# Graph attention and mixture of experts: raw x turned for the first blocks, mean taken out of W, W1 in four loads, new orders

### What does this kernel compute?

```python
def gnn(h, adj, W, a, gamma, beta):              # h = layernorm(x), 128 x 128 a graph
    Wh = h @ W
    s1, s2 = Wh @ a[:128, 0], Wh @ a[128:, 0]
    e = s1[:, :, None] + s2[:, None, :]
    e = where(e > 0, e, 0.2 * e);  e = where(adj > 0, e, -9e15)
    hp = softmax(e, axis=2) @ Wh
    return gelu((hp - mean(hp)) / sqrt(var(hp) + 1e-5) * gamma + beta)

def ffn(xn0, gamma, beta, Wr, br, W1, b1, W2, b2):   # 8 experts, 128 -> 256 -> 128
    xn = (xn0 - mean) * rsqrt(var + 1e-5) * gamma + beta
    w = softmax of the two largest of (xn @ Wr + br), 0 for the other experts
    return sum over e of w[e] * (gelu(xn @ W1[e] + b1[e]) @ W2[e] + b2[e])

x = x + gnn(layernorm(x), adj, ...)
x = x + ffn(layernorm(x), ...)
```

### What was edited?

For blocks 0 and 1 TensorE turns raw x as soon as it is loaded, and multiplies it ahead of softmax by one matrix of 130 columns: W with each row's mean over the inputs taken out (by a product with I - 1/128), and W a. ScalarE scales the result by 1/std (the values) and VectorE gives the node scores; normalise, and the product after softmax of blocks 0 and 1, fall away (probT times the values is h). W a comes from TensorE instead of VectorE. Scores of blocks 0 and 1 are built negated with their row minimum (`tensor_tensor_reduce`). Epsilon goes into a ninth number of each row's statistics, which saves a GpSimd operation before the root. gamma and beta of the attention are loaded as one row by the ScalarE queue and spread by TensorE; W1 is loaded and awaited in four parts; the split of b2 goes from VectorE to GpSimd. The last expert writes its three graphs to three banks, each awaited alone. `warm` becomes a transpose, 96 of them instead of 5, and all four lists are new.

```diff
 "PE":
-  node_scores.0 scores.0 node_scores.1 warm.0 probT.0 scores.1 mix.0 project.0 probT.1 mix.1 turn_rows.0
-  warm.0 warm.0 project.1 ffn_norm.0 warm.0 warm.0 logits.0 up.0.0 up.0.1 up.0.2 scores.2 up.0.3 down.0.0
+  (10 warm) node_scores.0 turn_W.0 (3 warm) W_a.0 (2 warm) mix.0 (3 warm) gnn_rows.0 scores.0 node_scores.1
+  (20 warm) probT.0 (6 warm) project.0 mix.1 scores.1 (24 warm) turn_rows.0 (3 warm) ffn_norm.0 (5 warm)
+  probT.1 (6 warm) logits.0 (14 warm) project.1 up.0.0 up.0.1 down.0.0 up.0.2 gatesT.0 down.0.1 bias_term.0
 "ACT":
-  node_scores.0 softmax.0 node_scores.1 split_W1_hi.0 split_W1_hi.1 split_W1_hi.2 split_W1_hi.3 probT.0 mix.0
-  softmax.1 probT.1 affine.0 turn_rows.0 mix.1 ffn_norm.0 up.0.0 up.0.1 up.0.2 affine.1 up.0.3 gatesT.0 up.0.4
+  node_scores.0 turn_W.0 W_a.0 scores.0 mix.0 gnn_rows.0 softmax.0 split_W1_hi.0 probT.0 node_scores.1
+  split_W1_hi.1 split_W1_hi.2 affine.0 scores.1 split_W1_hi.3 softmax.1 ffn_norm.0 probT.1 turn_rows.0
+  mix.1 up.0.0 up.0.1 up.0.2 gatesT.0 affine.1 up.0.3 up.0.4 up.0.5 up.0.6 up.0.7 ffn_norm.1 softmax.2
 "DVE":
-  norm_stats.0 normalise.0 W_a.0 norm_stats.1 mask.0 scores.0 normalise.1 mask.1 probT.0 split_W1_lo.0
-  split_b2.0 scores.1 project.0 affine.0 norm_stats.2 probT.1 mask.2 ffn_stats.0 normalise.2 ffn_norm.0
-  project.1 node_scores.2 logits.0 affine.1 gates.0 ffn_stats.1 bias_term.0 down.0.0 down.0.1 ffn_norm.1
+  norm_stats.0 mask.0 node_scores.0 mask.1 scores.0 norm_stats.1 probT.0 split_W1_lo.0 project.0
+  node_scores.1 affine.0 split_W1_lo.1 ffn_stats.0 scores.1 ffn_norm.0 norm_stats.2 probT.1 logits.0
+  norm_stats.3 project.1 gates.0 affine.1 normalise.2 bias_term.0 down.0.0 down.0.1 ffn_stats.1 down.0.2
 "POOL":
-  norm_stats.0 norm_stats.1 split_W1_lo.1 split_W1_lo.2 split_W1_lo.3 project.0 split_b2.0 norm_stats.2
+  norm_stats.0 norm_stats.1 project.0 ffn_stats.0 split_W1_lo.2 split_W1_lo.3 logits.0 ffn_norm.0
+  split_b2.0 project.1 norm_stats.2 norm_stats.3 affine.1 normalise.2 ffn_stats.1 ffn_norm.1 normalise.3
...
-            sp.dma_start(W1_sb[:, :, :], W1.rearrange("e k h -> k e h")).then_inc(W1_loaded, 16)
-            sp.dma_start(gnn_gamma_sb[:, :], gnn_gamma.partition_broadcast(128)).then_inc(gnn_loaded, 16)
-            sp.dma_start(gnn_beta_sb[:, :], gnn_beta.partition_broadcast(128)).then_inc(gnn_loaded, 16)
+            for part in range(W1_PARTS):
+                sp.dma_start(W1_sb[:, rows_of, :], W1v[:, rows_of, :]).then_inc(W1_loaded[part], 16)
...
+            scalar.dma_start(gnn_rows[:, 0, :], gnn_gamma.unsqueeze(0)).then_inc(gnn_loaded, 16)
+            scalar.dma_start(gnn_rows[:, 1, :], gnn_beta.unsqueeze(0)).then_inc(gnn_loaded, 16)
...
+                if stage == "scores" and b < EARLY_BLOCKS:          # ScalarE
+                    for j in range(n):
+                        ins = a.activation(mask[q][:, j, :], mask[q][:, j, :], ACT.Identity, bias=s12[q][:, 0, j:j + 1])
...
+                    if b < EARLY_BLOCKS:                            # ScalarE, mix
+                        for j in range(n):
+                            ins = a.activation(mixT[q][:, j, :], bank_c[:, j * VW:j * VW + D], ACT.Copy,
+                                               scale=rstd_a[q][:, j:j + 1])
...
-                        v.tensor_tensor(mask[q][:, 0:n, :], score_bank[b][:, 0:n * N].rearrange("p (g n) -> p g n", g=n),
-                                        mask[q][:, 0:n, :], ALU.add).then_inc(a_masked, 1)
+                        for j, s12_rows in enumerate(in_bank(score_bank[b], n)):
+                            ins = v.tensor_tensor_reduce(mask[q][:, j, :], s12_rows, mask[q][:, j, :], -1.0, HUGE,
+                                                         ALU.add, ALU.min, row_min[q][:, j:j + 1])
...
                 if stage == "warm":
-                    t.matmul(hid_bank[NHB - 1][:, 0:128], ident[:, :], ident[:, :], start=True, stop=True)
+                    t.transpose(hid_bank[2][:, 0:128], ident[:, :], ident[:, :])
+                if stage == "turn_W":
+                    t.transpose(hid_bank[0][:, 0:2], a_rows[:, :], ident[0:2, 0:2])
+                    t.matmul(hid_bank[0][:, 2:2 + D], W_sb[:, :], centre[:, :], start=True, stop=True)
+                    t.matmul(hid_bank[0][:, 2 + D:2 + 2 * D], centre[:, :], W_sb[:, :], start=True, stop=True)
...
                 if stage == "node_scores":
-                    pe.wait_ge(a_norm, b + 1)
-                    transposes(score_bank[b], [x_norm[q][:, j, :] for j in range(n)]).then_inc(a_xT, 1)
+                    pe.wait_ge(x_loaded[b], 16)
+                    transposes(turn_bank[b], [x_in[b][:, j, :] for j in range(n)]).then_inc(a_xT, 1)
...
+                if stage == "mix" and b < EARLY_BLOCKS:
+                    for j in range(n):
+                        ins = t.matmul(bank_c[:, j * VW:(j + 1) * VW], xT[b][:, j, :], values_rhs,
+                                       start=True, stop=True)
...
+                        lhsT, rhs = (probT[q][:, j, :], mixT[q][:, j, :]) if b < EARLY_BLOCKS else (mixT[q][:, j, :], W_sb[:, :])
+                        ins = t.matmul(bank_b[:, j * D:(j + 1) * D], lhsT, rhs, start=True, stop=True)
...
+                    if last:                                        # DVE, expert 7 of block 4, graph by graph
+                        dve.wait_ge(last_rows, j + 1)
+                    y = last_banks[j] if last else y_bank[e % NYB]
```

More of the change, by code:

```diff
@@ L24 @@
 EPS = 1e-5
+HUGE = 3e38
 NEG = -9e15
@@ L51 @@
[L51 to L55, removed]
@@ L56 @@
-        down.4.4 down.4.5 down.4.6 down.4.7
+        warm.0 warm.0 warm.0 warm.0 warm.0 warm.0 warm.0 warm.0 warm.0 warm.0 node_scores.0 turn_W.0 warm.0
+        warm.0 warm.0 W_a.0 warm.0 warm.0 mix.0 warm.0 warm.0 warm.0 gnn_rows.0 scores.0 node_scores.1 warm.0
+        warm.0 warm.0 warm.0 warm.0 warm.0 warm.0 warm.0 warm.0 warm.0 warm.0 warm.0 warm.0 warm.0 warm.0
+        warm.0 warm.0 warm.0 warm.0 warm.0 probT.0 warm.0 warm.0 warm.0 warm.0 warm.0 warm.0 project.0 mix.1
+        scores.1 warm.0 warm.0 warm.0 warm.0 warm.0 warm.0 warm.0 warm.0 warm.0 warm.0 warm.0 warm.0 warm.0
@@ new lines @@
+        warm.0 warm.0 warm.0 warm.0 warm.0 warm.0 warm.0 warm.0 warm.0 warm.0 warm.0 turn_rows.0 warm.0 warm.0
+        warm.0 ffn_norm.0 warm.0 warm.0 warm.0 warm.0 warm.0 probT.1 warm.0 warm.0 warm.0 warm.0 warm.0 warm.0
+        logits.0 warm.0 warm.0 warm.0 warm.0 warm.0 warm.0 warm.0 warm.0 warm.0 warm.0 warm.0 warm.0 warm.0
+        warm.0 project.1 up.0.0 up.0.1 down.0.0 up.0.2 gatesT.0 down.0.1 bias_term.0 up.0.3 up.0.4 down.0.2
+        down.0.3 up.0.5 up.0.6 up.0.7 scores.2 ffn_norm.1 down.0.4 down.0.5 logits.1 up.1.0 down.0.6 down.0.7
@@ new lines @@
+        probT.2 up.1.1 mix.2 up.1.2 project.2 down.1.0 gatesT.1 down.1.1 bias_term.1 up.1.3 up.1.4 up.1.5
+        scores.3 down.1.2 up.1.6 down.1.3 up.1.7 down.1.4 probT.3 down.1.5 mix.3 ffn_norm.2 down.1.6 down.1.7
+        project.3 up.2.0 logits.2 up.2.1 up.2.2 up.2.3 gatesT.2 up.2.4 bias_term.2 down.2.0 scores.4 down.2.1
+        up.2.5 down.2.2 down.2.3 probT.4 up.2.6 ffn_norm.3 up.2.7 down.2.4 mix.4 logits.3 down.2.5 down.2.6
+        up.3.0 project.4 up.3.1 up.3.2 down.2.7 gatesT.3 up.3.3 bias_term.3 down.3.0 down.3.1 up.3.4 up.3.5
@@ new lines @@
+        split_W1_hi.1 split_W1_hi.2 affine.0 scores.1 split_W1_hi.3 softmax.1 ffn_norm.0 probT.1 turn_rows.0
+        mix.1 up.0.0 up.0.1 up.0.2 gatesT.0 affine.1 up.0.3 up.0.4 up.0.5 up.0.6 up.0.7 ffn_norm.1 softmax.2
+        up.1.0 probT.2 up.1.1 mix.2 gatesT.1 up.1.2 up.1.3 up.1.4 affine.2 up.1.5 up.1.6 softmax.3 probT.3
+        up.1.7 ffn_norm.2 mix.3 up.2.0 up.2.1 up.2.2 up.2.3 gatesT.2 affine.3 up.2.4 softmax.4 up.2.5 up.2.6
+        ffn_norm.3 probT.4 mix.4 up.2.7 up.3.0 up.3.1 up.3.2 gatesT.3 affine.4 up.3.3 up.3.4 up.3.5 up.3.6
@@ L65 @@
+        up.3.7 ffn_norm.4 up.4.0 up.4.1 up.4.2 up.4.3 gatesT.4 up.4.4 up.4.5 up.4.6 up.4.7
     """,
     "DVE": """
-        norm_stats.0 normalise.0 W_a.0 norm_stats.1 mask.0 scores.0 normalise.1 mask.1 probT.0 split_W1_lo.0
-        split_b2.0 scores.1 project.0 affine.0 norm_stats.2 probT.1 mask.2 ffn_stats.0 normalise.2 ffn_norm.0
-        project.1 node_scores.2 logits.0 affine.1 gates.0 ffn_stats.1 bias_term.0 down.0.0 down.0.1 ffn_norm.1
-        scores.2 down.0.2 norm_stats.3 down.0.3 norm_stats.4 down.0.4 down.0.5 logits.1 probT.2 gates.1 down.0.6
@@ L71 @@
[L71 to L75, removed]
@@ L76 @@
-        down.3.7 bias_term.4 down.4.0 down.4.1 down.4.2 down.4.3 down.4.4 down.4.5 down.4.6 down.4.7
+        norm_stats.0 mask.0 node_scores.0 mask.1 scores.0 norm_stats.1 probT.0 split_W1_lo.0 project.0
+        node_scores.1 affine.0 split_W1_lo.1 ffn_stats.0 scores.1 ffn_norm.0 norm_stats.2 probT.1 logits.0
+        norm_stats.3 project.1 gates.0 affine.1 normalise.2 bias_term.0 down.0.0 down.0.1 ffn_stats.1 down.0.2
+        down.0.3 node_scores.2 ffn_norm.1 mask.2 scores.2 down.0.4 normalise.3 down.0.5 down.0.6 norm_stats.4
```

(104 more changed lines are left out.)

202 lines of the change are left out of this document (112 added, 90 removed).

### What does the profiler show before the change?

One profiled execution on the slowest core, in us unless ns is written; L12 is line 12 of the kernel. 1 busy time (PEld: TensorE's weight loads), 2 busy tenths in 40 slices (PEclk: granted clock), 3 DMA queues, 4 the chain that ended last, 5 costly groups with the idle time before them and its releaser, 6 DMA issues.

```text
span 154.4 us, 2929 instructions; the slowest of 8 cores (152.1 to 154.4 us)
## 1 busy us (share of the span) xinstructions
PE 136.2 (88%) x939; PEld 127.6 (83%) x939; DVE 108.5 (70%) x453; ACT 80.0 (52%) x158; POOL 44.6 (29%) x77
## 2 busy tenths in 40 slices
PE   0157839699999999999999999999999999999990
PEld 0046728599999999899879889998899999999990
DVE  0464989993998999996998676799384675243262
ACT  3006446237598746794473574839827332636500
POOL 5220954762222772032635303021232010000000
PEclk9999999999999999999999999999999999999999
DMA  3585991000000010000100000001000000110001
GB/s 82 134 251 141 278 279 31 0 0 4 0 4 4 2 34 0 0 4 0 51 2 4 0 0 0 0 4 54 18 0 0 4 0 0 39 33 0 0 0 51
DMA packets 9294, 5.83 MB, mean 38 GB/s; under 512 B 944, under 2 KB 8768, under 8 KB 9280
## 3 DMA queue, kind: packets, MB, share of 16 engines
q1 hardware_dynamic: 8992, 5.46, 12.6%
q10 hardware_dynamic: 288, 0.20, 0.8%
HBM read 4.60 MB, written 1.05 MB: 37 GB/s over the span
## 4 chain that ended last, share of the span: by engine, by line
PE 60%; DVE 16%; issue 8%; DMA 5%; SPq 5%; POOL 3%; ACT 1%; DVEq 0%; POOLq 0%; ACTq 0%
PE y_bank L736 31%; PE hid_bank L765 8%; PE hid_bank L766 8%; PE hid_bank L771 8%; DMA b_rows<-L_ffn_b_dram 5%; DVE acc L521 2%; PE bank_a L849 2%; DVE score L600 2%; SPq L287 1%; DVE x_norm L527 1%; PE bank_a L775 1%; DVE y_norm L527 1%; SPq L286 1%; DVE st_h L507 1%; POOL xn_lo L406 1%
## 5 line engine op out<-in xcount | busy, mean ns | idle before, releaser
L434 ACT ACTIVATE hid<-hid_bank,b_sb 128x384 f32<-128x384 f32 (+2 forms) x80 | 45.8, 604 | 32.8 <-PE hid_bank L771 32.5
L736 PE MATMUL y_bank<-W_sb,hid 128*128 128x128 f32 x512 | 62.1, 276 | 0.2 <-DVE acc L521 0.2
L736 PEld LDWEIGHTS y_bank<-W_sb,hid 128*128 128x128 f32 x512 | 60.2, 192 | 1.0 <-issue 0.5
L521 DVE SCALAR_TENSOR_TENSOR acc<-y_bank,gate,acc 128x128 f32<-128x128 f32 x128 | 36.6, 344 | 20.1 <-PE y_bank L736 19.8
L765 PE MATMUL hid_bank<-xn_hi,W_lo 128*128 128x384 f32 (+2 forms) x80 | 31.0, 388 | 0.0
L766 PE MATMUL hid_bank<-xn_hi,W_hi 128*128 128x384 f32 (+2 forms) x80 | 28.8, 360 | 0.0
L771 PE MATMUL hid_bank<-xn_lo,W_hi 128*128 128x384 f32 (+2 forms) x80 | 27.8, 358 | 0.0
L771 PEld LDWEIGHTS hid_bank<-xn_lo,W_hi 128*128 128x128 f32 x80 | 15.7, 198 | 1.5
L766 PEld LDWEIGHTS hid_bank<-xn_hi,W_hi 128*128 128x128 f32 x80 | 16.0, 200 | 1.0
L765 PEld LDWEIGHTS hid_bank<-xn_hi,W_lo 128*128 128x128 f32 x80 | 15.9, 199 | 1.0
L406 POOL TENSOR_TENSOR xn_lo<-xn,xn_hi 128x384 fp32r<-128x384 f32 (+2 forms) x5 | 5.3, 1053 | 16.9 <-ACT xn L493 16.9
(11 more groups left out here) (106 smaller groups left out, 177.0 us busy)
## 6 DMA issues: line engine op xcount, KB each, us to landing
W_sb<-L_ffn_W_dram SPq DMA_DIRECT2D x1, 1024.0 KB, 11.6
x_in<-x_dram SPq DMA_DIRECT2D x2, 256.0 KB, 7.2
adj_in<-adj_dram SPq DMA_DIRECT2D x2, 256.0 KB, 5.5
out_dram<-acc SPq DMA_DIRECT2D x2, 256.0 KB, 2.3
x_in<-x_dram SPq DMA_DIRECT2D x2, 192.0 KB, 5.9
adj_in<-adj_dram SPq DMA_DIRECT2D x2, 192.0 KB, 6.1
out_dram<-acc SPq DMA_DIRECT2D x2, 192.0 KB, 2.1
x_in<-x_dram SPq DMA_DIRECT2D x1, 128.0 KB, 3.4
```

The lines of the kernel that those rows point to most:

```text
L434: a.activation(hid[e % NH][:, h, 0:tokens], hid_bank[m % NHB][:, 0:tokens], ACT.Gelu, bias=b1_sb[:, m:m + 1]).then_inc(act[m], 1)
L521: ins = v.scalar_tensor_tensor(acc[q][:, j, :], y_bank[e % NYB][:, j * D:(j + 1) * D], gate[q][:, j, e:e + 1], acc[q][:, j, :], ALU.mult, ...
L736: ins = t.matmul(y_bank[e % NYB][:, j * D:(j + 1) * D], hid[e % NH][:, h, cols], W2_sb[:, e * HH + h, :], start=(h == 0), stop=(h == HH - 1))
```

### How long did it take before?

| | |
|---|---|
| time, median of 3 runs (lowest to highest) | 157.95 us (157.87 to 158.13) |
| profiled execution, span of its slowest core (core 3) | 154.4 us |
| spans of the 8 cores | 152.1 to 154.4 us |
| mean granted TensorE clock | core 3 1.000, others 0.956 to 0.967 |
| busy on core 3: PE, DVE, ACT, POOL | 136.2, 108.5, 80.0, 44.6 us |

### What was expected?

TensorE, never idle from the first expert on, was taken to bound the kernel. Start 5.3, clock 2 and tail 0.5, less 1.3 for new stalls, gave 6.5 us gained, so 151.5 us, range 148.8 to 154.5.

### What happened to the run time?

New time over old: 0.976, so faster.

| | before | after |
|---|---|---|
| time, median (lowest to highest) | 157.95 us (157.87 to 158.13) | 154.55 us (153.79 to 154.74) |
| ratio, 95% interval | | 0.976, 0.973 to 0.980 |
| slowest core of the profiled execution, span | core 3, 154.4 us | core 5, 152.7 us |
| spans of its 8 cores | 152.1 to 154.4 us | 147.3 to 152.7 us |
| mean granted clock, cores | 0.956 to 1.000 | 0.988 to 1.000 |

The time is the slowest core's span and about 1.7 us (154.46 and 152.7 in the execution profiled after, 153.79 and 152.1 in another). By that I estimate that the profiled execution of before, 154.4 us long, took about 156.1 us and was a quick one: at the median its slowest core would span about 156.2.

The account below looks back on a forecast made before the run.

Parts of the forecast that it names:

- Start: Before the first expert: `project.0` moves from 18.64 to about 13 us, `up.0.0` from 31.82 to about 26.5; gain about 5.3 us.
- Clock in the first experts: From `up.0.0`: products of 256 columns at TensorE's upper level, 0.12 instead of 0.21 us; about 2 of some 4.1 us go.
- new stalls: First experts: VectorE, 88% busy, meets gates.0, affine.1 and normalise.2 relatively earlier; about 1.3 us lost.
- Tail: Last sums on VectorE, 0.87 us behind TensorE: one bank for each graph hides about 0.5 us.
- The forecast's way to a slower kernel: Chain to `project.1` ends as late as before, VectorE starves first experts 2.5 us more: 159.5 us; chance of slower 0.04.
- blamed b2 as well: Start before the change: b2's load lands at 16 us and its VectorE split holds block 1's scores; `project.0` starts at 18.64.

### Why the prediction had the direction, but twice the gain

The time was 154.55 us, 0.05 us above the range of 148.8 to 154.5; 151.5 was forecast from 157.95. The gain was 3.4 us instead of 6.5. The main cause: the first expert starts earlier, as forecast, but the core that ends last is one whose TensorE spends much of the start at the lower clock level, with rows of fillers (transposes whose result nobody reads) on its chain, and VectorE is slowed there beside GpSimd. That core began the first expert at 30.6 us, while the quick cores began at 25.1, ahead of the forecast 26.5. With 5 fillers instead of 96 the kernel took 151.94 us instead of 154.5, and its slowest core began at 27.9. With all 96 fillers and GpSimd's splits of W1 moved behind the normalisation it took 152.06 us.

- **Start, forecast 26.5 us instead of 31.8, gain 5.3.** This is the step that failed: it put `project.0` (the product that gives block 0's h) at about 13 us and charged nothing for the fillers ahead of it and behind it. It forecast the clock only for `up.0.0`, where it was indeed at the upper level, and not for the way there. `project.0` came at 12.1 us on a quick core and at 15.9 on the slowest. In the profiled execution some cores reached the upper level at 5.2 us, the slowest at about 15 us. Until then each filler takes 0.20 us, and 20 of them kept the transposes of block 0's probabilities 2.2 us behind a finished softmax; 14 more kept `project.1` 1.4 us behind its values. With 10 fillers instead of 20 in the first row the kernel took 153.14 us, 1.4 less. In all eight timed executions of the changed kernel at least one core was late: the slowest spanned 152.1 to 153.0 us, the quickest 147.1 to 148.1. The Trainium skill, page "TensorE: Matmul & The Clock Gate", section "Part 1: The HAM clock gate", says the window that raises the clock runs freely, so one kernel can measure different numbers of slow products from run to run. The trace agrees that the moment is not fixed by the program: 5.2 us on one core, about 15 on another. That the free-running window is the cause of it, no run here shows.
- **Contention in the start, 2.1 us of VectorE's time on the chain, a term the forecast did not have.** Beside GpSimd's splits of W1, VectorE's 128x3 operation took 1.23 us instead of 0.15 and the two normalisations 1.62 instead of 0.60. One wait that moved the splits behind them gave 152.06 us and brought the first expert forward by 1.0 us on the quickest core and 1.9 on the slowest, where TensorE no longer idled 2.3 us and fell back to the lower level. The normalisations took 1.56 us before the change too, so theirs is a cost that was kept; the one on the 128x3 operation is new. The Trainium skill, page "SBUF — State Buffer", section "SBUF: two separate sides", has VectorE and GpSimd share one port pair as an exclusive lock; a VectorE operation with two inputs in SBUF needs it against a GpSimd operation that reads SBUF. The 128x3 one has two, and the trace agrees: it lasts until the first split is done (17.99 to 19.22 us, the two splits 17.90 to 20.42).
- **Clock in the first experts, forecast 2 us.** The first products did shrink from 0.21 to 0.12 us, and all of them together took 1.1 us less. But TensorE idled 1.2 us more, nearly all of it in waits for VectorE, which was busy 8.98 of the first 9.40 us. From the first expert to the last product it was 119.05 us, before 119.02. The run with 5 fillers had the first products at the lower level and lost 0.3 us by it. This term was worth nearly nothing, and the forecast's 1.3 us for new stalls was taken from the same time.
- **Tail, forecast 0.5 us**: 0.4, by the profile alone.
- **The forecast's way to a slower kernel** (the chain to `project.1` ends as late as before, and VectorE starves the first experts by 2.5 us more) did not come: the first expert started 1.2 us earlier on the slowest core. Its 159.5 us comes to about 159.3 from the forecast's own terms.
- **What the earlier start comes from.** With 5 fillers, putting the W1 casts back ahead of block 0's probabilities, and the b2 split on VectorE, cost 2.0 us (153.90 against 151.94, on two chips), of which 1.2 us is start; by the trace it is the casts. The forecast blamed b2 as well; that load and split cost nothing once the order is new. The rest of the 3.9 us between the starts of before and of the kernel with 5 fillers (31.8 and 27.9) is left to raw x and the early product with their orders. That was not tried alone: the old start with only the loads and the split altered took 161.15 us, for delays of its own.
- **Sum.** The profiled execution of before, from which 31.8 us was read, was quicker than the median by about 1.8 us (its span with 1.7 us gives 156.1 against 157.95). Against it the change gained 1.7 us: 1.2 in the start, nothing in the experts, 0.4 in the tail. The other 1.7 us of the measured 3.4 is that the old kernel's slowest core usually came later than in the profiled execution. Fourteen later executions of it on two other chips agree: the slowest core spanned 154.5 to 158.3 us, the quickest 152.0 to 153.5. What made it late there, no profile shows, so half of the gain has no cause shown.

### What carries over to other kernels?

Fillers in an in-order queue are work on the chain as soon as the clock is at its lower level: price them at the lower rate, and keep their sum shorter than the wait they fill. A faster TensorE is worth something only where no other engine is nearly full beside it; read the busy share of the next engine in that stretch first. With several cores on one program read the start on each of them, since the time is the unluckiest one's.

### What did the hardware show that was not expected?

- Cores with the same program, whose first 5 us agree within 0.15 us, reached TensorE's upper level at 5.2 or at about 15 us; the record still gave a clock of 1.00 for the stretch where fillers took 0.20 us.
- After about 2.3 us without work (waiting for `y_norm`) core 5 fell back to the lower level (granted 0.50 from 26 to 28 us), while core 1, after the same wait, did not (5 fillers 0.71 us). With the wait cut to 0.2 us no core did.
- Fewer fillers made the cores more alike: spans of 149.4 to 150.3 us with 5, against 147.3 to 152.7 with 96.
